# A macaron block (expert mixture, attention, expert mixture): GpSimd's last bias and rstd a batch ahead, 19 instead of 20 tiles in the second mixture's first part, VectorE's last expert choice directly behind the attended rows

**Profiler page.** One profiled execution on the slowest core, in us unless ns is written; L12 is line 12 of the kernel. 1 busy time (PEld: TensorE's weight loads), 2 busy tenths in 40 slices (PEclk: granted clock), 3 DMA queues, 4 the chain that ended last, 5 costly groups with the idle time before them and its releaser, 6 DMA issues.

```text
span 420.7 us, 8930 instructions
## 1 busy us (share of the span) xinstructions
PE 350.4 (83%) x2540; PEld 316.7 (75%) x2541; DVE 277.6 (66%) x683; ACT 256.2 (61%) x665; POOL 255.4 (61%) x287
## 2 busy tenths in 40 slices
PE   4751799999995897798999999977886599999990
PEld 4651299999994587596979798966763499999990
DVE  4787045445483589879888888899996354545440
ACT  3660566667672595476886978764444266777750
POOL 6357771000575777787684848476877977765551
PEclk9865799999998899899999999999887599999996
DMA  8993233122341386535364450504123446622110
GB/s 242 407 313 96 68 106 95 56 70 75 100 114 36 75 190 136 105 85 118 87 116 101 102 103 2 102 2 101 38 90 113 125 128 175 193 87 65 54 39 0
DMA packets 82317, 45.36 MB, mean 108 GB/s; under 512 B 47068, under 2 KB 77278, under 8 KB 82032
## 3 DMA queue, kind: packets, MB, share of 16 engines
q1 hardware_dynamic: 77168, 34.31, 32.5%
q0 software_dynamic: 4832, 10.51, 7.8%
q10 hardware_dynamic: 288, 0.19, 0.2%
HBM read 24.48 MB, written 20.88 MB: 108 GB/s over the span
## 4 chain that ended last, share of the span: by engine, by line
PE 48%; POOL 18%; DVE 17%; issue 7%; DMA 5%; SPq 1%; ACT 1%; POOLq 0%; ACTq 0%; DVEq 0%
PE bank L1457 16%; PE bank L1448 15%; POOL late_rows_d L550 5%; POOL late L570 4%; POOL rows_d L550 4%; PE bank L1535 3%; DVE nmax L1129 3%; DVE osh L1168 2%; PE bank L1439 2%; PE bank L1570 2%; PE bank L1402 1%; POOL part L396 1%; DVE rowsum L890 1%; DMA xs<-late_rows_d 1%; PE bank L1516 1%
## 5 line engine op out<-in xcount | busy, mean ns | idle before, releaser
L1067 DVE TENSOR_SCALAR hT<-bank 128x512 f32<-128x512 f32 x78 | 53.9, 692 | 62.7 <-PE bank L1448 62.5
L1457 PE MATMUL bank<-wo,hT 128*128 x624 | 85.0, 279 | 1.7 <-ACT hT L701 1.7
L1448 PE MATMUL bank<-xT,fcb 128*128 128x128 f32 x624 | 83.9, 278 | 0.7 <-ACT xT L685 0.7
L1448 PEld LDWEIGHTS bank<-xT,fcb 128*128 128x128 f32 x624 | 77.1, 194 | 1.4 <-ACT xT L685 1.4
L1457 PEld LDWEIGHTS bank<-wo,hT 128*128 128x128 f32 x624 | 75.7, 191 | 2.5 <-issue 2.4
L695 ACT ACTIVATE fcb<-fc 128x512 f32 x78 | 49.0, 629 | 43.7 <-PE bank L1448 43.5
L570 POOL DMA_INDIRECT late<-y_d,slot x32 | 31.6, 988 | 51.6 <-DMA y_d<-ys 42.3
L561 POOL DMA_INDIRECT out_rows<-late x39 | 38.4, 984 | 23.7 <-DVE late L1076 16.6
L781 ACT ACTIVATE late<-bank,nmax 128x128 f32<-128x128 f32 (+2 forms) x128 | 46.5, 409 | 9.0 <-DVE nmax L1129 8.2
L701 ACT ACTIVATE hT<-hT 128x512 f32<-128x512 f32 x78 | 48.9, 627 | 3.5 <-DVE hT L1067 3.3
L1535 PE MATMUL bank<-kT,qT 128*128 128x128 f32 (+4 forms) x256 | 48.7, 319 | 0.0
(11 more groups left out here) (187 smaller groups left out, 698.3 us busy)
## 6 DMA issues: line engine op xcount, KB each, us to landing
ks<-k_d SPq DMA_DIRECT2D x32, 192.0 KB, 3.2
late_rows_d<-hT SPq DMA_DIRECT2D x5, 1028.0 KB, 7.7
rows_d<-late SPq DMA_DIRECT2D x2, 1280.0 KB
xs<-rows_d SPq DMA_DIRECT2D x20, 128.0 KB
xs<-late_rows_d SPq DMA_DIRECT2D x20, 128.0 KB
y_d<-ys SPq DMA_DIRECT2D x39, 64.0 KB
fc<-in_w_fc SPq DMA_DIRECT2D x1, 2048.0 KB, 15.6
k_d<-qkg SPq DMA_DIRECT2D x8, 192.0 KB, 2.3
```

Of the source, the lines that this page charges most:

```text
L1067: nc.vector.tensor_scalar(hT[:, v, :, :].rearrange("p k c -> p (k c)"), bank[v][:, :], 0.0, None, ALU.max).then_inc(r_s, 1)
L1448: mm = pe.matmul(bank[v][:, k * 128:(k + 1) * 128], fcb[:, v, k * 128:(k + 1) * 128], xT[:, v, :], start=True, stop=True)
L1457: mm = pe.matmul(bank[OUT_BANK[f] + v][:, 0:128], hT[:, v, k, :], wo[:, ds(e, 1), k, :], start=(k == 0), stop=(k == KT - 1))
```

**Starting point.**

| | before |
|---|---|
| median of 3 runs | 421.96 us |
| the profiled execution's own time | 422.52 us |
| its span in the trace | 420.7 us |
| TensorE matmul busy | 350.4 us, 83% |
| VectorE busy | 277.6 us, 66% |
| ScalarE busy | 256.2 us, 61% |
| GpSimd busy | 255.4 us, 61% |
| chain that ended last: TensorE / GpSimd / VectorE / issue / DMA | 48 / 18 / 17 / 7 / 5% |
| of it, the scatters of line 550 into `late_rows_d` | 5% |
| second mixture's first pair transposed at | 330.30 us |
| its seventh pair transposed at | 354.28 us |

**Reference program.**

```python
x = x + 0.5 * ffn(layernorm(x))        # x: 8 batches x 512 tokens x 128, f32 = 32 tiles of 128 rows
x = x + attn(layernorm(x))             # 16 heads of 8, causal windows of 128, 64, ... 4 keys, gated
x = x + 0.5 * ffn(layernorm(x))

def ffn(x):                            # 8 experts, 128 -> 512 -> 128
    logits = einsum('btd,ed->bte', x, router_w)
    mask = one_hot(argmax(softmax(logits)), 8)
    h = square(relu(einsum('btd,edh->ebth', x, expert_fc)))
    return einsum('ebtd,bte->btd', einsum('ebth,edh->ebtd', h, expert_proj), mask)

def layernorm(x): return (x - mean(x)) / sqrt(var(x) + 1e-5)
```

**Modification.** The rows of batch 4 get their inverse root and are normalised in GpSimd's batch 6 instead of its batch 7, and the output bias of batch 7 is added there too, all ahead of the weighted values (`light_parts`); VectorE has the variance of batch 4 ready two units earlier. The second mixture's first part has 19 tiles, the second 13. VectorE chooses the second part's experts directly behind `attended(7)`; the bookkeeping of the first part's blocks (`place_blocks(1, 0)`), which gives ScalarE and TensorE the experts of the blocks, moves from the last unit of batch 7 to behind that choice, and batch 7's scaled variance from ahead of the slots to behind them. TensorE multiplies 2 and 7 times into a bank that nobody reads (`keep_busy`) instead of 1 and 1.

```diff
-SEG = ((slice(0, 18), slice(18, N_TILES)), (slice(0, 20), slice(20, N_TILES)))
+SEG = ((slice(0, 18), slice(18, N_TILES)), (slice(0, 19), slice(19, N_TILES)))
...
-                if 3 <= i:
+                if 3 <= i < B - 1:
                     roots(2 + i, batch(i - 3))
                     normalise(pool, 1, (root_s, 2 + i), batch(i - 3))
-                if i != 1:
+                if i != 1 and i < B - 1:
                     add_output_bias(i)
+                if i == B - 2:
+                    add_output_bias(B - 1)
+                    roots(B + 1, batch(B - 4))
+                    normalise(pool, 1, (root_s, B + 1), batch(B - 4))
                 if i + 1 < B:
                     light_parts(pool, i, i % 2)
...
             scatter(1, 0, slice(0, 16), 8)
-            scatter(1, 0, batch(4), 9)
+            scatter(1, 0, slice(16, SEG[1][0].stop), 9)
             for i in range(5, B):
                 roots(i + 5, batch(i))
                 normalise(pool, 1, (root_s, i + 5), batch(i))
...
-                    dve.wait_ge(att_s, SEG[1][h].stop // 4)
+                    dve.wait_ge(att_s, -(-SEG[1][h].stop // 4))
...
-                (7, 6): lambda: place_blocks(1, 0),
...
-                    if n == (6 if i == 2 else 5) and i + 1 < B:
+                    if n == (6 if i == 2 else 3 if i == B - 2 else 5) and i + 1 < B:
                         scaled_variance(7 + i - 2, batch(i - 2))
...
             attended(B - 1)
+            choose(1, 1, 4)
+            place_blocks(1, 0)
             half_attended(B)
             row_sums(batch(B - 1))
             means(batch(B - 1))
             scaled_variance(13, batch(B - 2))
-            choose(1, 1, 4)
-            scaled_variance(14, batch(B - 1))
             count_blocks(1, 1, 2)
             bases(1, 1)
             place_tokens(1, 1, 2)
+            scaled_variance(14, batch(B - 1))
...
             pe.wait_ge(ptc_s, UNITS * B)
-            keep_busy(1)
+            keep_busy(2)
             rank(1, 1, 2)
-            keep_busy(1)
+            pe.wait_ge(att_s, B)
+            keep_busy(7)
             ffn(1, {})
```

**Outcome.** The kernel now needs 0.76% less time.

The changed kernel took 420.12 us (median of 20 runs, 416.7 to 422.18), the kernel before in the same comparison 423.47 us (20 runs, 419.87 to 426.7). The ratio is 0.9924 with an interval of 0.9902 to 0.9946: 3.2 us faster, between 2.3 and 4.2.

A forecast was written before the change was run, and what follows sets the result against it. Two GpSimd scatter chains were taken to bound the time where the change acts: second scatters start 3.4 us earlier, the thirteenth gives 1.27 back, leaving 2.1; 421.96 - 2.1 = 419.9 us, range 418.2 to 422.0.

The forecast's parts named there:

- the moved 4.2 us fit into GpSimd's idle time: GpSimd: inverse root, rows and bias, 4.2 us, should fit in its 6.68 us idle stretch; first scatters end 5.4 us earlier.
- the seventh pair's load has no slack: Second mixture: the seventh load waited 1.1 us for the scatters, its pair transposed at 354.28, just as TensorE got there.
- ScalarE's first copies and the dummy matmuls hold the first pair to some 4 us earlier: Second mixture's start: copies behind late experts and last squares, and seven dummies, limit the first pair's gain to some 4 us.
- the second part's scatters start only at about 331.9: GpSimd: last root needs the variance behind the slots; first scatter at about 331.9 instead of 335.30, 3.4 us earlier.
- The slots had been forecast to stay where they were: VectorE, second part: slots ended at 328.54 before and were to stay near 328.6.
- the bookkeeping in front and the rank ready in time: VectorE, before the slots: bookkeeping added in front costs 1.9 us; the rank now ready in time saves 0.6.
- the forecast let TensorE's dummies bind: Batch 7's last gate: without bookkeeping ahead, attended rows come about 1.1 us earlier, where TensorE's dummies then bind.
- The limit that the forecast named: GpSimd's last root must wait for VectorE's variance behind the slots, though GpSimd would be free early.
- the change could end slower, at 422.6 us: Rival: attended rows no earlier, VectorE slowed by a microsecond or more, seventh pair later; slower by over 1%: chance 0.03.
- a second chain: GpSimd's second scatters, 335.30 to 350.3, gating the seventh load: 3.4 us earlier start, 1.27 given back, 2.1 at the end.

**Why the prediction was right in its direction and its place, and too small.**

The forecast was 419.9 us, a gain of 2.1 us with a range of 418.2 to 422.0; measured were 420.12 us and a gain of 3.2 us (2.3 to 4.2) against 423.47 for the kernel before. That the two absolute times lie 0.2 us apart is in part luck: the forecast started from 421.96, the median of three runs, and from 423.47 the same sum gives 421.4.

Times "from attention's first transposes" below are counted from the start of TensorE's first transposes of attention, at 133.24 us of the trace before and 136.31 of the changed one, since the changed kernel's traced execution had lost 3.1 us ahead of them in code that is the same. Besides these two there are traces of four variants, each of one execution: the moved work put back, the move alone, 20 tiles instead of 19 in the first part, and two dummy matmuls (into the bank that nobody reads) instead of nine.

**The main cause.** GpSimd carries an unbroken chain from batch 7's products to the last scatter of the second part, 32 scatters and three normalisations, and the load of the second mixture's seventh pair of blocks waits for its end. The change takes one root, four rows and one bias, 4.2 us (296.30 to 300.48 before), out of that chain and puts them where GpSimd sat idle for 6.68 us. With this work put back and all else of the change kept, the kernel took 424.33 us, 1.0028 (0.9996 to 1.0059) of the time before: the gain was gone. With the move alone it took 419.12 us, 0.9873 (0.9821 to 0.9924): the gain was there. In the traces the last scatter comes, counted from attention's first transposes, at 216.1 us before and with the work put back, and at 211.9 (changed kernel) and 212.8 (move alone) with it moved; the seventh pair's transposes follow at 221.0 and 220.8, and at 216.7 and 217.6. Before the change, and with the move alone, TensorE came to the seventh pair without idle time, so that its own path from the first pair set the time there as much as the last scatter did. That path had to end earlier too. Before the change it started at the first pair's load, for which TensorE waited 5.31 us and which waits for the first part's scatters; the same move brings these forward. With the move alone the first pair came 3.4 us earlier, as did the seventh, and what held it then was VectorE's choice and the dummies behind it.

The first and the seventh pair in the trace of the kernel before:

```profile
330.30 0.66 PE L1439 MATMUL bank<-cst,xs 128*128 128x128 f32 x2 [5.31 <-DMA xs<-late_rows_d]
...
354.28 0.42 PE L1439 MATMUL bank<-cst,xs 128*128 128x128 f32 x2
```

**That the moved 4.2 us fit into GpSimd's idle time ahead of batch 7's weighted values: right.** They ended at 288.07, the weighted values started at 290.20, and 2.13 us of idle time are left. The first scatter comes 3.8 us earlier, counted from attention's first transposes, and the last 4.2; before the change two of the scatters between them took 1.54 and 1.11 us instead of 0.96, afterwards one took 1.06.

**That the seventh pair's load has no slack and everything behind it only shifts: right.** Behind the seventh pair the six traces take 66.4 to 66.6 us to the end of the span. In the kernel before, the load waited 1.1 us for the scatters and TensorE met the pair without idle time; in the changed one the load waited 2.3 us and TensorE 1.06.

**That ScalarE's first copies and the dummy matmuls hold the first pair to some 4 us earlier, where the scatters alone would give 5.4: right.** Its transposes came 4.3 us earlier, directly behind the dummies. With two dummies instead of nine they came another 1.6 us earlier, but TensorE then waited 2.00 us for ScalarE's copies, and the first matmuls started where they had with nine (193.6 us against 193.5 from attention's first transposes).

**That the second part's scatters start only at about 331.9, since the last root waits for the variance behind the slots: the step that was mis-sized.** The forecast took 3.4 us off the start of the second scatters, from 335.30, and gave back 1.27 for the thirteenth, 2.1 in all. (Its 331.9 is the slots at 328.6 and the root and rows, 2.9, with some 0.4 for the variance and the issue, which its text does not list.) In the changed kernel's trace the second scatters start 5.5 us earlier, counted from attention's first transposes (196.6 against 202.1), and with 1.27 given back the end is 4.2 earlier. GpSimd waited at most 0.1 us for the root's variance. The slots had been forecast to stay where they were, 195.3 us after attention's first transposes; they came at 193.2. Behind batch 7's attended rows (the projection added to the residual) VectorE took 9.1 us to the slots instead of 8.0, about what the forecast had for the bookkeeping in front and the rank ready in time (+1.9, -0.6). It was the attended rows themselves that ended 3.2 us earlier, instead of 1.1:

- From the end of batch 6's attended rows to that of batch 7's it was 8.3 us before and 5.7 after, 2.6 less. The bookkeeping taken away ahead of the gate (VectorE's division and weighting of batch 7's attended values, ahead of the projection) gave 1.8 of it, not 1.1: the forecast let TensorE's dummies bind, but they ended with the gate and held nothing up. The projection gave 0.8 more, because TensorE ran it at full clock (granted clock over 317 to 320 us: 1.00, before 0.65), without the 1.09 us of idle time that it had ahead of the projection's transposes; it took 1.95 us before, 2.18 with the move alone, and 1.19 in the four traces with the new order. This part is not chance: the stretch took 5.7 us with the work put back and with 20 tiles as well, and 8.5 with the move alone, which keeps VectorE's old order. With two dummies it took 6.6, since there TensorE was late and its matmuls ahead of the gate did hold VectorE up, by 0.41 us.
- The path up to batch 6's attended rows was 0.6 us shorter. That is within the scatter of single executions: the six traces have it between 178.4 and 180.4 us, in code that the change leaves nearly alone.

The end of batch 6's attended rows, the start of the gate and the projection of batch 7, before:

```profile
311.73 0.55 DVE L1208 TENSOR_TENSOR rows<-bank,rows 128x384 f32<-128x384 f32 x1
...
313.99 0.20 DVE L1177 TENSOR_REDUCE gsum<-ge 128x4 f32<-128x64 f32 x1
...
317.63 1.95 PE L1605 MATMUL bank<-wproj_r,fcb 128*128 128x136 f32 x8 [0.69 <-ACT fcb L805]
```

and in the changed kernel:

```profile
314.18 0.55 DVE L1212 TENSOR_TENSOR rows<-bank,rows 128x384 f32<-128x384 f32 x1
...
314.64 0.21 DVE L1181 TENSOR_REDUCE gsum<-ge 128x4 f32<-128x64 f32 x1
...
318.28 1.19 PE L1609 MATMUL bank<-wproj_r,fcb 128*128 128x136 f32 x8 [0.69 <-ACT fcb L809]
```

**The limit that the forecast named exists, but close behind the one that binds.** In the changed kernel's trace the variance was ready at 329.69 and the root started at 329.77. In the traced run with two dummies GpSimd waited 0.77 and 1.44 us for the variances, and its seventh pair came at 218.4 instead of 216.7. How often the changed kernel's own executions meet this is open; it may be why the measured gain of 3.2 us is less than the 4.3 us of the profiled pair.

**That the change could end slower, at 422.6 us, by attended rows no earlier and VectorE slowed by the work moved beside it: did not come.** The attended rows came 3.2 us earlier and the seventh pair 4.3.

**The rest of the change was worth nothing that was measured.** With the slots 2.4 us earlier and the full clock at the projection, but the moved work put back, the time stayed that of the kernel before. With 20 tiles instead of 19 it was 0.9870 (0.9798 to 0.9942) of the time before, and the stretch from first to last scatter was the same 48.4 us. With two dummies it was 0.9898 (0.9861 to 0.9936), and with the move alone 0.9873 against 0.9924 for the whole change, with intervals that overlap. Effects under 2 to 3 us, either way, these intervals would not show.

**What to carry to other kernels.**

Where one engine works through a list without waiting, its total up to the event that others wait for is what counts: taking work out of the list into the engine's own idle time paid 4.2 us for 4.2 us of work in the changed kernel's trace and 3.3 with the move alone, and shifting an item within the list, one tile from the first part to the second, paid nothing. Look also at the other engine's own path to the same event: here it had no slack either, and the gain came because the work stood ahead of both. When a forecast lets a second chain take over after the gain, size that chain in the new order from its own last steps, and check whether it is really later than the first: here the two met within 0.1 us, where the forecast had the second some 2 us behind, and that was its error. Compare single traces from a common point behind the noisy part; here 3.1 us lost ahead of attention hid most of a 4.3 us gain.

**What the runs showed of the hardware.**

The granted clock at the start of the first mixture is not the same from run to run, in code that is the same. Over 52 to 60 us it was 1.00 before and 0.58 in the changed kernel, and eight matmuls took 1.06 us or 1.91; at 1.00 TensorE is at its level of 2.4 GHz, and 0.58 is a mean with most of the stretch at 1.2. The engine had idled 1.49 us ahead of the first pair in the one and 2.19 us in the other. From the first pair's transposes, which came 0.27 us earlier in the changed kernel, to the third's, which came 2.68 later (60.83 against 58.15), that made 2.95 us of the 3.1 by which attention started later. Over the same 52 to 60 us the traces of the four variants granted 0.59, 0.79, 0.79 and 1.00, and attention started at 136.58, 134.15, 134.00 and 133.02 us. The Trainium skill, in the section "What's actually happening" of its page "TensorE: Matmul & The Clock Gate", calls the number of matmuls at the low clock "run-variable": the same kernel has more of them in one run than in another. The traces agree.

GpSimd's indirect scatters keep a steady pace: 0.96 us each and 0.30 between them, but for the first of a part (1.07 to 1.12) and one to three between the fifth and the tenth of each trace, which took up to 1.57. That makes 32 of them and three normalisations in 48.4 to 48.9 us in five of the six traces; the sixth is the run in which GpSimd waited 2.2 us. The instruction is not the transfer: the last scatter of the changed kernel starts at 348.20, takes 0.96 us by its row, and the chain of waits gives 2.46 us until its rows have landed. The Trainium skill's page "Perfetto Trace Analysis", section "DMA Instruction — SWDGE (GPSIMD)", says that the end shown for such an instruction is that of making the descriptors, not of moving the data. The trace agrees in so far as the rows land 1.5 us after the end shown; what the instruction does in its 0.96 us no trace here shows.
